# Rebuilding the last attention of an eight-layer kernel: prepared keys and values, grouped queries, a mask from TensorE, two score buffers

### What is the reference?

```python
q = (Q @ Wq.T).reshape(n, s, 16, 8).transpose(0, 2, 1, 3)      # 16 heads of 8
k = (K @ Wk.T).reshape(n, s, 16, 8).transpose(0, 2, 1, 3)      # K = V = context
v = (V @ Wv.T).reshape(n, s, 16, 8).transpose(0, 2, 1, 3)
scores = jnp.einsum('nhqd,nhkd->nhqk', q, k) / math.sqrt(8)
scores = jnp.where(pm, scores, neg_inf)                        # rows
scores = jnp.where(attention_mask[:, None, :, :], scores, neg_inf)   # row and key
attn = jax.nn.softmax(scores, axis=-1)
attn = jnp.where(jnp.isnan(attn), 0.0, attn)
out = jnp.einsum('nhqk,nhkd->nhqd', attn, v) ...  @ Wo.T
x = x + out                                                    # Q = layernorm(x)
```

### What does the change do?

The keys and values of all 16 tiles are made from the context while the third layer is routed: keys after the second layer's last expert, values between the routing's rank products and its table products, and ScalarE keeps both in a buffer that is free by then. At the attention's start TensorE turns each group of four tiles and projects its queries with one matmul of 512 columns; GpSimd starts on the first tile when all queries are there, and copies each tile's queries as well as spreading its keys. The mask is no longer added by VectorE: TensorE writes it to the score banks, as a matmul of a diagonal matrix of -1e30 with the hidden keys, and the scores are accumulated on it. Scores alternate between two pairs of banks; VectorE takes the maximum and subtracts straight from PSUM. ScalarE copies each tile's values from the kept buffer. The old function keeps only what the first attention uses.

```diff
...
+class AheadOfAttention:
+    def __init__(self, sh, m, w, store):
+        self.m, self.w = m, w
+        flat = store[:, :, :].rearrange("p e f -> p (e f)")
+        self.kT, self.v = flat[:, 0:TOK], flat[:, TOK:2 * TOK].rearrange("p (t b f) -> p t b f", t=NT, b=2)
+        self.k_ps, self.k_ready = sh.counted_semaphore("k_in_psum", NG), sh.counted_semaphore("k_ready", NG)
+        self.v_ps, self.v_ready = sh.counted_semaphore("v_in_psum", NG), sh.counted_semaphore("v_ready", NG)
+    def keys(self, pe):
+        m = self.m
+        pe.wait_ge(*m.turns.ready(3 * m.turns.E))
+        for g in range(NG):
+            pe.matmul(m.banks[2 + g], self.w["k"], m.ctxT[:, g * GW:(g + 1) * GW], start=True, stop=True
+                      ).then_inc(self.k_ps.sem, 1)
+    def keep_keys(self, act):
+        for g in range(NG):
+            act.wait_ge(*self.k_ps(g + 1))
+            act.activation(self.kT[:, g * GW:(g + 1) * GW], self.m.banks[2 + g], ACT.Copy).then_inc(self.k_ready.sem, 1)
+    def values(self, pe):
+        m = self.m
+        wv = self.w["v"].rearrange("p (c u d) -> p c u d", u=2, d=D // H)
+        for g in range(NG):
+            if g == 0:
+                pe.wait_ge(*m.all_written(NTILE))
+            if g >= 2:
+                pe.wait_ge(*self.v_ready(g - 1))
+            for i in range(GT):
+                for b in range(2):
+                    at = (g * GT + i) * P + b * S
+                    for u in range(2):
+                        mm = pe.matmul(m.banks[6 + g % 2][u * S:(u + 1) * S, i * P + b * S:i * P + (b + 1) * S],
+                                       m.ctxT[:, at:at + S], wv[:, :, u, :], start=True, stop=True)
+            mm.then_inc(self.v_ps.sem, 1)
+    def keep_values(self, act):
+        for g in range(NG):
+            act.wait_ge(*self.v_ps(g + 1))
+            act.activation(self.v[:, g * GT:(g + 1) * GT, :, :].rearrange("p t b f -> p (t b f)"), self.m.banks[6 + g % 2],
+                           ACT.Copy).then_inc(self.v_ready.sem, 1)
+def prepared_attention(sh, m, tag, start, w, ahead):
+    nc = sh.nc
+    dh = D // H
+    scale = float(dh) ** -0.5
+    L = Layer()
+    with ExitStack() as scope:
+        def sb(name, shape, dt=F32):
+            return scope.enter_context(nc.sbuf_tensor(f"{tag}_{name}", shape, dt))
+        qT = sb("qT", [P, 2, P])
+        kexp = sb("kexp", [P, 2, 2, HP, S])
+        vbd = sb("vbd", [P, 2, 2, H, dh + 1])
+        prob = sb("prob", [P, 2, H, S])
+        probT = sb("probT", [P, 2, HP, P])
+        mx = sb("mx", [P, 2, H])
+        rc = sb("rc", [P, 2, H])
+        on = sb("on", [P, 2, P])
+        oT = sb("oT", [P, 2, P])
+    norm = NormAll(sh, m, None)
+    L.norm = norm
+    pS, pP, pO, J2 = (m.pair0, m.wide[0]), m.wide[1], m.banks[6], m.banks[7]
+    signal = sh.counted_semaphore
+    vones = signal("vones_set", 5)
+    q_ps, q_all = signal("q_in_psum", NG), signal("q_ready", NG)
+    qT_ready, kexp_ready, vbd_ready = signal("ctx1_ready", NT), signal("kexp_ready", NT), signal("vbd_filled", 2 * NT)
+    scores_ready, mx_ready, sub_ready = signal("scores_ready", NT), signal("max_chain", NT), signal("sub_ready", NT)
+    prob_ready, probT_ps, probT_ready = signal("prob_ready", NT), signal("probT_in_psum", 2 * NT), signal("probT_ready", 2 * NT)
+    o_ps, rc_chain, on_ready = signal("o_in_psum", NT), signal("rc_chain", 2 * NT), signal("on_ready", NT)
+    oT_ps, oT_ready, out_ps = signal("oT_in_psum", NT), signal("oT_ready", NT), signal("out_in_psum", NT)
+    x_done = signal("x_done", NT)
+    L.done = x_done(NT)
+    LO, HI, END = 7, NT - 1, NT + 4
+    def tensor(pe):
+        for g in range(NG):
+            norm.turn(pe, g)
+            pe.wait_ge(*norm.xnT_ready(g + 1))
+            pe.matmul(m.banks[2 + g], w["q"], m.XNT[:, g * GW:(g + 1) * GW], start=True, stop=True).then_inc(q_ps.sem, 1)
+        m.begin(pe, start)
+        pe.wait_ge(*q_all(NG))
+        def scores(t, p):
+            pe.wait_ge(*qT_ready(t + 1))
+            pe.wait_ge(*kexp_ready(t + 1))
+            if past(t, 2):
+                pe.wait_ge(*sub_ready(t - 1))
+            apart(pe, m)
+            for u in range(2):
+                pe.matmul(pS[p][:, u, :].rearrange("p (h k) -> p h k", k=S), m.hidden_square[:, :],
+                          m.hidden_keys[:, bass.ds(t, 1), :].broadcast_to([P, HP, S]), start=True, stop=False,
+                          skip_group_check=True)
+            for b in range(2):
+                for u in range(2):
+                    rows = slice(u * S, (u + 1) * S)
+                    mm = pe.matmul(pS[p][b * S:(b + 1) * S, u, :], qT[rows, p, b * S:(b + 1) * S],
+                                   kexp[rows, p, b].rearrange("p h k -> p (h k)"), start=False, stop=True,
+                                   skip_group_check=True)
+            mm.then_inc(scores_ready.sem, 1)
+        def turn_out(t, p):
+            pe.wait_ge(*on_ready(t + 1))
+            if past(t, 1):
+                pe.wait_ge(*oT_ready(t))
+            pe.transpose(J2[:, 0:P], on[:, p, :], m.ident[:, :]).then_inc(oT_ps.sem, 1)
+        def weigh_values(t, p):
+            pe.wait_ge(*probT_ready(2 * t + 2))
+            pe.wait_ge(*vbd_ready(2 * t + 2))
+            if past(t, 1):
+                pe.wait_ge(*on_ready(t))
+            for c in range(HP):
+                for b in range(2):
+                    mm = pe.matmul(pO[b * S:(b + 1) * S, c * 18:c * 18 + 18], probT[:, p, c, b * S:(b + 1) * S],
+                                   vbd[:, p, b, 2 * c:2 * c + 2, :].rearrange("p h d -> p (h d)"),
+                                   start=True, stop=True)
+            mm.then_inc(o_ps.sem, 1)
+        def project(t, p):
+            pe.wait_ge(*oT_ready(t + 1))
+            if past(t, 1):
+                pe.wait_ge(*x_done(t))
+            pe.matmul(J2[:, P:2 * P], oT[:, p, :], w["o"], start=True, stop=True).then_inc(out_ps.sem, 1)
+        def turn_probs(t, p):
+            pe.wait_ge(*prob_ready(t + 1))
+            if past(t, 1):
+                pe.wait_ge(*probT_ready(2 * t))
+            for c in range(HP):
+                tr = pe.transpose(pP[:, c // 4, c % 4 * P:c % 4 * P + P],
+                                  prob[:, p, 2 * c:2 * c + 2, :].rearrange("p h k -> p (h k)"), m.ident[:, :])
+                if c % 4 == 3:
+                    tr.then_inc(probT_ps.sem, 1)
+        def step(n, p):
+            q = 1 - p
+            if live(n):
+                scores(n, p)
+            if live(n - 3):
+                turn_out(n - 3, q)
+            if live(n - 2):
+                weigh_values(n - 2, p)
+            if live(n - 3):
+                project(n - 3, q)
+            if live(n - 1):
+                turn_probs(n - 1, q)
+        pipeline(pe, step, LO, HI, END)
+    def scalar(act):
+        for g in range(NG):
+            norm.evacuate(act, g)
+            act.wait_ge(*q_ps(g + 1))
+            act.activation(m.XNT[:, g * GW:(g + 1) * GW], m.banks[2 + g], ACT.Copy).then_inc(q_all.sem, 1)
+        m.begin(act, start)
+        act.wait_ge(*vones(5))
+        def values(t, p):
+            if past(t, 2):
+                act.wait_ge(*o_ps(t - 1))
+            for u in range(2):
+                rows = slice(u * S, (u + 1) * S)
+                act.activation(vbd[rows, p, :, u::2, 0:dh],
+                               ahead.v[rows, bass.ds(t, 1), :, :].rearrange("p o b (c d) -> p (o b) c d", d=dh),
+                               ACT.Copy).then_inc(vbd_ready.sem, 1)
+        def step(n, p):
+            q = 1 - p
+            if live(n - 3):
+                t = n - 3
+                act.wait_ge(*oT_ps(t + 1))
+                if past(t, 2):
+                    act.wait_ge(*out_ps(t - 1))
+                act.activation(oT[:, q, :], J2[:, 0:P], ACT.Copy).then_inc(oT_ready.sem, 1)
+            if live(n - 1):
+                values(n - 1, q)
+            if live(n - 1):
+                t = n - 1
+                if past(t, 2):
+                    act.wait_ge(*o_ps(t - 1))
+                for half in range(2):
+                    act.wait_ge(*probT_ps(2 * t + half + 1))
+                    act.activation(probT[:, q, 4 * half:4 * half + 4, :].rearrange("p c q -> p (c q)"), pP[:, half, :],
+                                   ACT.Copy).then_inc(probT_ready.sem, 1)
+            if live(n):
+                act.wait_ge(*sub_ready(n + 1))
+                pr = prob[:, p].rearrange("p h k -> p (h k)")
+                act.activation(pr, pr, ACT.Exp, scale=scale).then_inc(prob_ready.sem, 1)
+        pipeline(act, step, LO, HI, END)
+    def gpsimd(pool):
+        for g in range(NG):
+            norm.rstd(pool, g)
+        m.begin(pool, start)
+        pool.memset(vbd[:, :, :, :, :].rearrange("p a b h d -> p (a b h d)"), 0.0).then_inc(vones.sem, 1)
+        for u in range(2):
+            for a in range(2):
+                pool.wait_ge(*vones(1 + 2 * u + a))
```

(125 more changed lines are left out.)

4 lines of the change are left out of this document (2 added, 2 removed).

### What did one profiled run look like?

How to read it: one execution, slowest core, us unless ns; L and a number is a source line. 1 busy time by engine, 2 the same in 40 slices (tenths; PEclk the granted TensorE clock), 3 DMA queues, 4 the chain that set the end, 5 groups by cost and what they waited for, 6 DMA issues and landing times.

```text
span 996.5 us, 24233 instructions
## 1 busy us (share of the span) xinstructions
PE 783.5 (79%) x8057; PEld 646.9 (65%) x8057; DVE 651.3 (65%) x1641; ACT 468.0 (47%) x948; POOL 371.2 (37%) x470
## 2 busy tenths in 40 slices
PE   6998889999999879998299983479893499849005
PEld 3776788888888668996298872379883266633005
DVE  3886765777777677776655336633334699967895
ACT  3786425544555244443066541046562166615753
POOL 5663602111110080110367772047773466310800
PEclk9999698999999969999699996569997599958557
DMA  6300000000000000004434224011214000000001
GB/s 190 97 0 1 1 1 2 2 3 1 0 0 2 1 1 22 20 18 144 125 95 115 76 48 114 21 30 52 53 52 108 1 3 0 1 0 0 0 0 43
DMA packets 49218, 36.06 MB, mean 36 GB/s; under 512 B 7665, under 2 KB 44978, under 8 KB 49138
## 3 DMA queue, kind: packets, MB, share of 16 engines
q1 hardware_dynamic: 43420, 24.45, 8.7%
q0 software_dynamic: 4992, 10.23, 3.8%
q10 hardware_dynamic: 726, 0.33, 0.1%
HBM read 26.73 MB, written 8.26 MB: 35 GB/s over the span
## 4 chain that ended last, share of the span: by engine, by line
PE 55%; DVE 18%; POOL 11%; issue 7%; ACT 4%; DMA 3%; DVEq 1%; ACTq 1%; SPq 0%; POOLq 0%
PE psum L1140 7%; POOL y_scratch L1903 5%; POOL E_rows L1895 5%; PE psum L738 3%; PE psum L680 3%; PE psum L643 3%; PE psum L1781 3%; PE psum L658 3%; PE psum L373 2%; PE psum L2078 2%; PE psum L347 2%; PE psum L317 2%; DVE X L1986 2%; PE psum L1109 2%; PE psum L1806 2%
## 5 line engine op out<-in xcount | busy, mean ns | idle before, releaser
L1781 PE MATMUL psum<-E_XT,E_weights 128*128 128x128 f32 x780 | 104.1, 282 | 1.5 <-DVE E_XT L1931 0.8
L1781 PEld LDWEIGHTS psum<-E_XT,E_weights 128*128 128x128 f32 x780 | 96.9, 198 | 2.9 <-DVE E_XT L1931 1.5
L1895 POOL DMA_INDIRECT E_rows<-rows_scratch,route_token_of x78 | 76.5, 981 | 58.0 <-DVE route_token_of L1614 29.9
L1903 POOL DMA_INDIRECT y_scratch<-E_y,route_place_of x78 | 77.9, 998 | 32.5 <-issue 20.7
L1397 DVE SCALAR_TENSOR_TENSOR X<-psum,E_gates,X 128x128 f32<-128x128 f32 x256 | 71.8, 344 | 26.3 <-PE psum L1140 25.9
L493 POOL TENSOR_TENSOR A_kexp<-A_kT,hmask 128x512 f32<-128x512 f32 x64 | 66.4, 1058 | 27.6 <-ACT A_kT L414 27.6
L1140 PEld LDWEIGHTS psum<-E_w,E_h 128*128 128x128 f32 x512 | 67.9, 194 | 11.4 <-ACT E_h L1226 5.9
L1226 ACT ACTIVATE E_h<-psum,cols 128x512 f32<-128x512 f32 x64 | 43.8, 687 | 61.5 <-PE psum L1111 61.5
L1140 PE MATMUL psum<-E_w,E_h 128*128 128x128 f32 x512 | 68.8, 278 | 4.6 <-ACT E_h L1226 3.9
L198 POOL TENSOR_TENSOR rstd<-vareps,nhalf 128x4 f32<-128x4 f32 x24 | 24.7, 1031 | 124.1 <-DVE vareps L192 124.1
L1862 ACT ACTIVATE E_h<-psum,cols 128x128 f32<-128x128 f32 x156 | 44.5, 368 | 55.4 <-PE psum L1781 55.4
(11 more groups left out here) (320 smaller groups left out, 2133.5 us busy)
## 6 DMA issues: line engine op xcount, KB each, us to landing
routed_back<-y_scratch SPq DMA_DIRECT2D x16, 256.0 KB, 4.6
E_first<-in_L_xattn_W SPq DMA_DIRECT2D x1, 2048.0 KB, 8.9
L1w<-in_L_xattn_W SPq DMA_DIRECT2D x8, 256.0 KB, 4.6
rows_scratch<-xn SPq DMA_DIRECT2D x8, 256.0 KB, 2.3
E_w<-in_L_ffn_routed_w SPq DMA_DIRECT2D x28, 64.0 KB, 1.8
E_raw<-in_L_ffn_w_down SPq DMA_DIRECT2D x8, 176.0 KB
E_rows<-rows_scratch,route_token_of POOLq DMA_INDIRECT x78, 2.9
y_scratch<-E_y,route_place_of POOLq DMA_INDIRECT x78, 2.3
```

The source lines that it names most:

```text
L1781: mm = pe.matmul(out[:, c * P:(c + 1) * P], WE[:, p, (k0 + c) * P:(k0 + c + 1) * P], XT[:, p, :], start=True, stop=True)
L1895: pool.indirect_dma_start(out=xg[:, i % 4, :], out_offset=None, in_=rows[:, :], in_offset=bass.IndirectOffsetOnAxis(ap=disp.token_of[:, i: ...
L1903: pool.indirect_dma_start(out=yrows[:, :], in_=y[:, i % 3, :], in_offset=None, out_offset=bass.IndirectOffsetOnAxis(ap=disp.place_of[:, i: ...
```

### What were the times without the change?

| | us |
|---|---|
| median of 3 runs | 997.4 (996.21 to 999.2) |
| the profiled execution: own time | 998.37 |
| the profiled execution: span of the trace | 996.5 |
| busy in the span: TensorE (PE) / VectorE (DVE) | 783.5 / 651.3 |
| busy in the span: ScalarE (ACT) / GpSimd (POOL) | 468.0 / 371.2 |
| mean granted TensorE clock, share of full | 0.875 |

### What happened to the run time?

New time over old: 0.9861, so faster.

| | before | rebuilt |
|---|---|---|
| median, us | 998.3 (996.21 to 999.76) | 984.31 (983.81 to 988.67) |
| ratio to before, 95% interval | | 0.9861 (0.9839 to 0.9883) |
| the profiled execution: own time / span | 998.37 / 996.5 | 988.67 / 986.9 |

The rebuilt kernel is 1.4% faster, 13.9 us (0.0139 x 998.3). So stretches are compared by their own lengths.

What follows compares the result with a forecast made beforehand. VectorE paced the old 5.14 us tile with TensorE nearly as busy; after the change TensorE would pace it at about 4.2 us. Sum: 997.4 - 14 + 2 + 3 = 988.4; predicted 988.5 us, 8 in 10 within 981.5 to 996.

Steps and rivals of the forecast that it cites:

- TensorE paces the tile: Last attention's steady state: with the change TensorE takes about 4.2 us a tile and sets its length, VectorE about 3.9 us.
- The mask: Last attention, each tile: two added 512-column matmuls on TensorE, taken as 0.2 to 0.9 us each, estimate 0.4.
- The projections taken away: Last attention, each tile: keys, values and queries leave TensorE, 0.45 us each, 4.77 - 1.35 = 3.4 us left.
- Two score pairs: Last attention: two score banks let VectorE run beside TensorE; no size of their own was given.
- The steady gain: Last attention: fifteen tile periods, each 0.95 us less, gain 14 us.
- Values in the routing: Third layer's routing: values of 16 tiles at 0.70 us, 11 us, put into a 6.2 us wait; 2 us late.
- The start: Last attention's start: query turning and projection before the first keys, and the mask, delay the first softmax by 3 us.
- The way to a slower kernel: Mask matmuls at 0.9 us each (5.2 us a tile, no gain), values and start adding 7 us: 1004; slower 0.08.

### Why was the prediction right?

The forecast was 988.5 us (981.5 to 996); the kernel took 984.31. The path was right, a shorter tile paced by TensorE against a longer start; the size was 5 us short in the gain (9 us forecast, 13.9 measured), mostly in the steady part and the values.

- **The main cause.** The tile of the last attention fell from 5.14 to 4.08 us, because three limits were lowered together: VectorE's work, TensorE's work and the cycle of the score banks. Put back alone, each makes the tile 4.69 us or longer. Putting any one back took most or all of the 13.9 us: with the mask on VectorE again the kernel took 1008.84 us (ratio to before 1.0101), with the projections issued again 1000.89 us (1.0007), with one pair of score banks 997.05 us (0.9967), against 984.31 us (0.9861).
- **TensorE paces the tile.** Forecast at 4.2 us, measured 4.08: it is busy 44.00 of 44 us, and the chain of waits there is TensorE alone. That the number came so close is partly luck, as two terms were off and cancelled. The mask was put at 0.8 us and cost 0.47. The projections taken away were put at 1.35 us, the recorded 0.45 us of the values three times; issued again they stood for 0.82 us on the chain of waits (keys 0.22, queries 0.22, values 0.38) and added 1.03 us to the tile. Their records are longer than that (0.39, 0.39 and 0.45 us), as the records of neighbouring matmuls overlap. Without the mask the tile still took 3.85 us, as TensorE then waited for VectorE.
- **Two score pairs.** The forecast gave them half a sentence, as what lets VectorE run beside TensorE; without them the kernel is 10.6 us longer. Before, the masking pass copied the scores out and freed the one pair of banks. Now maximum and subtraction both read PSUM, and with one pair the next scores wait for both passes: 4.69 us a tile. The second pair is the price of moving the mask.
- **The steady gain.** Forecast 14 us for fifteen periods; the stretch from the first softmax pass to the last subtraction gave 17.7 (79.1 to 61.4). The fifteen periods gave 16.5 of it (75.4 to 58.9), with shorter first tiles, and the last tile, with two passes for three, 1.2. The drain behind it is 0.9 us shorter, which the sum left out.
- **Values in the routing.** The forecast counted 2 us for the values of all tiles, which are made while TensorE waits for the routing tables; measured 0: from ScalarE's last move of prepared weights to its move of the routing table it is 51.5 us before (601.50 to 652.98) and 51.4 after (607.26 to 658.69). The values were priced by a row of one tile at half clock, 0.70 us, 11 us for 16; they ran in 5.13 us, inside the 6.2 us in which TensorE waited anyway. The clock is the smaller part of this error. At half clock, from 643.90 to 646.50, 48 of the 128 matmuls started, 0.43 us for the eight of a tile; at that pace all would take about 6.9 us (an estimate), since in a long row the records overlap. The clock was full from there on and saved the rest. Keys ran in an earlier wait.
- **The start.** For turning and projecting all queries ahead of the first scores the forecast counted 3 us; measured 4.7 (10.63 to 15.36). GpSimd spread the first keys only after the last queries, although keys need no queries; with that wait moved behind the spreading, 2.1 us of it came back in the trace. With the mask left out, which stands in front of the first scores with 1.19 us at half clock, 1.1 us came back. For the rest the timeline shows two projections of 2.08 us each at half clock in front of the first scores; they were not undone, so their share is not shown.
- **The way to a slower kernel** that the forecast named (mask at 0.9 us a matmul, values and start 7 us) did not come: a mask matmul cost 0.24 us, and values and start 4.7 us together.

### What carries over to other kernels?

Where two engines are near full in one pipelined step (here 66.22 and 64.93 of 70 us), relief of one alone is worth little: list what each engine and each shared buffer needs per step, and lower all that lie above the length wanted. A pass that is removed may have freed a buffer; when its work moves, follow who frees the buffer now. Prices for work that is put into a wait elsewhere should come from a row in which such work runs back to back (here 0.43 us a tile instead of 0.70, both at half clock), and then at the clock that it brings about; and a stage's start should be summed operation by operation, as it was here the only part that became longer.

### What did the runs show of the hardware?

- With less work TensorE ran slower. With the mask on VectorE and about 3.6 us of TensorE a tile (4.08 - 0.47), pauses of 1.6 to 1.8 us were each followed by the half clock, and tiles took up to 6.6 us. With the projections added again a pause of 1.56 us in the first tiles was followed by a lower clock too, but from 820 to 872 us, with pauses of 0.2 to 0.5 us, the clock was 1.00; tiles took 4.94 us there and the kernel 1003.07 us instead of 1008.84.
- GpSimd's copy of a 128x128 tile fell from 1.29 us to 0.29, with the same shape. In the timeline of before (first fence, VectorE, then GpSimd: start us, us) it ran beside a subtraction that read both operands from SBUF; in that of the rebuilt kernel (second fence) the subtraction reads its scores from PSUM:

```profile
844.84 1.45 DVE L558 TENSOR_TENSOR A_prob<-A_prob,A_mx 128x1024 f32<-128x1024 f32 x1
...
845.15 1.29 POOL L499 COPY A_ctx<-ctxT 128x128 f32 x1
```

```profile
828.85 1.23 DVE L795 TENSOR_TENSOR A_prob<-psum,A_mx 128x1024 f32<-128x1024 f32 x1
...
829.64 0.29 POOL L757 COPY A_qT<-XNT 128x128 f32 x1
```

The subtraction fell from 1.45 to 1.23 us too. With the mask put back on VectorE the subtraction reads both operands from SBUF again, but does not run beside the copy (844.04 us, the copy 843.45 us): there it took 1.23 us and the copy 0.29. So neither is slow by itself, only the two side by side. The Trainium skill, "GPSIMD Engine Reference", section "1. Specifications", says that GpSimd shares its SBUF interfaces with VectorE and that the two contend when a VectorE instruction has two SBUF inputs; the rows agree. GpSimd was not the limit (before it waited 1.88 us a tile for keys), so the copy's share of the gain is small; the subtraction's 0.2 us counts in VectorE's tile. How much of the kernel's time it makes, no run shows.
- The first two of the four groups of table products of the routing took 1.07 us each instead of 1.90, at a granted clock of 1.00 (0.50 before), which had risen while TensorE made the values ahead of them. It gained nothing, since they wait for VectorE's tables (1.16 us ahead of the first), and the last two took 1.90 us again.
